# Four attention layers written out batch by batch in place of four two-batch loops

## What was changed

The loop goes. Own batches 3 to 12 are written out by the same `steps` that writes the others. The batch numbers are integers there, so each semaphore target and each address is a constant. The table `ORDER` is as before, and `steps` sorts by the place in it, which for a single layer is the order of the table. SP's stream is unchanged.

```diff
@@ -478,10 +477,8 @@
                         after[n, own]()
 
             def middle(n, do):
-                with eng.Fori(1, (B - 3) // 2) as i:
-                    for own in (1, 2):
-                        for what, u, whose in ORDER[n][kind]:
-                            do(what, u, i, own + AWAY[whose])
+                for own in range(3, B - 3):
+                    steps((n, do, own))
 
             for own in range(-2, 3):
                 steps((n1, do1, own))
```

## The computation

```
x = x + L0_xattn(norm(x), ctx)    # 8 heads of 64
x = x + L0_ffn(norm(x))           # causal attention (16 heads of 64, rope), then 31 experts, top 3
x = x + L1_xattn(norm(x), ctx)    # 16 heads of 8
x = x + L1_ffn(norm(x))           # causal attention (16 heads of 8, rope), then 8 experts, top 2
x = x + L2_xattn(norm(x), ctx)    # a linear layer
x = x + L2_ffn(norm(x))           # 32 experts, top 4, with a capacity
x = x + L3_xattn(norm(x), ctx)
x = x + L3_ffn(norm(x))           # quantized gate, up and down products
```

## The kernel as it stood

| | |
|---|---|
| Profiled execution: its own time | 1336.87 us |
| Its span from first to last instruction | 1335.1 us |
| Mean granted TensorE clock | 0.960 |
| PE busy | 1162.5 us (87%) |
| DVE busy | 998.1 us (75%) |
| ACT busy | 879.8 us (66%) |
| POOL busy | 561.0 us (42%) |
| Packets of the instruction queues | 83 (45 of q8, 38 of q14) |

### One profiled run, no edit

The page is one execution under the profiler, slowest core; times in us unless marked ns, Lnnn a source line. Parts: engine busy times, 40 slices in busy tenths (PEclk is TensorE's granted clock), DMA queues, the critical chain, the costliest instruction groups (busy, mean ns, idle before and its releaser), DMA issues.

```text
span 1335.1 us, 30739 instructions
## 1 busy us (share of the span) xinstructions
PE 1162.5 (87%) x10071; PEld 898.4 (67%) x10082; DVE 998.1 (75%) x2234; ACT 879.8 (66%) x2407; POOL 561.0 (42%) x670
## 2 busy tenths in 40 slices
PE   7888889999988999997888888888999989997814
PEld 4667777777766788885666777766788666666403
DVE  6666677676767899997777766766666787887687
ACT  4766466555664799995778777763566447775584
POOL 5710376666663222255222231132877417881100
PEclk8999999999998999997999999997999899998867
DMA  5230000000002566650000000003222027650001
GB/s 161 64 91 15 20 1 2 0 0 0 0 2 70 190 211 213 209 202 1 2 0 0 17 28 0 0 2 113 87 87 83 1 56 200 190 136 1 1 0 32
DMA packets 38823, 83.12 MB, mean 62 GB/s; under 512 B 6066, under 2 KB 19762, under 8 KB 38740
## 3 DMA queue, kind: packets, MB, share of 16 engines
q1 hardware_dynamic: 38740, 82.07, 19.9%
HBM read 80.40 MB, written 1.64 MB: 61 GB/s over the span
## 4 chain that ended last, share of the span: by engine, by line
PE 62%; ACT 15%; DVE 12%; issue 7%; POOL 2%; DMA 1%; DVEq 0%; ACTq 0%; SPq 0%; POOLq 0%
PE score_bank L1665 18%; ACT h_all L1099 11%; PE f_bank L1699 6%; PE score_bank L1524 5%; PE f_bank L1425 5%; PE turn_bank L1540 4%; PE turn_bank L1699 3%; PE out_bank L1580 3%; PE out_bank L1699 3%; PE out_bank L1549 2%; DVE top_score L2009 1%; PE f_bank L1450 1%; PE out_bank L1591 1%; PE f_bank L1457 1%; PE out_bank L1566 1%
## 5 line engine op out<-in xcount | busy, mean ns | idle before, releaser
L1099 ACT ACTIVATE h_all<-score_bank,top_score 128x128 f32<-128x128 f32 x896 | 276.5, 400 | 101.8 <-DVE top_score L2009 101.8
L1665 PE MATMUL score_bank<-parts 128*128 128x512 f32 x1040 | 298.4, 405 | 9.4 <-DVE h_parts L2215 6.6
L1665 PEld LDWEIGHTS score_bank<-parts 128*128 128x128 f32 x1040 | 193.9, 192 | 74.8 <-DVE h_parts L2215 17.8
L2009 DVE TENSOR_REDUCE top_score<-score_bank 128x4 f32<-128x512 f32 x224 | 143.0, 681 | 105.8 <-PE score_bank L1524 105.8
L2215 DVE TENSOR_TENSOR h_parts<-score_bank,h_parts 128x512 fp32r<-128x512 f32 x260 | 178.2, 685 | 2.3 <-ACT h_parts L1214 2.1
L1214 ACT ACTIVATE h_parts<-score_bank 128x512 fp32r<-128x512 f32 x260 | 155.5, 598 | 31.6 <-PE f_bank L1699 8.2
L781 POOL TENSOR_TENSOR small<-small,half_neg 128x4 f32<-128x4 f32 (+4 forms) x24 | 36.6, 1529 | 178.3 <-DVE small L1984 83.1
L1540 PE MATMUL turn_bank<-CF,h_all 128*128 128x128 f32 x512 | 82.3, 284 | 31.9 <-DVE work L2021 20.5
L1540 PEld LDWEIGHTS turn_bank<-CF,h_all 128*128 128x128 f32 x512 | 55.7, 142 | 58.3 <-DVE work L2021 17.2
L806 POOL TENSOR_TENSOR h_all<-h_all,prob_rec 128x512 f32<-128x512 f32 x64 | 66.5, 1047 | 64.1 <-DVE prob_rec L2013 63.9
L2187 DVE TENSOR_TENSOR score_bank<-work,score_bank 128x512 f32<-128x512 f32 x124 | 86.3, 696 | 8.5 <-ACT score_bank L1191 5.1
(11 more groups left out here) (418 smaller groups left out, 2651.8 us busy)
## 6 DMA issues: line engine op xcount, KB each, us to landing
work<-gates_l0m SPq DMA_DIRECT2D x62, 512.0 KB, 3.8
W0X<-gates_l2m SPq DMA_DIRECT2D x32, 256.0 KB, 3.8
CTX<-gates_l2m SPq DMA_DIRECT2D x32, 256.0 KB, 3.8
wset<-in_l0m SPq DMA_DIRECT2D x32, 128.5 KB, 3.5
W0X<-gates_l1m SPq DMA_DIRECT2D x8, 512.0 KB, 4.0
wset<-in_l1m SPq DMA_DIRECT2D x8, 384.0 KB, 4.5
CTX<-gates_l1m SPq DMA_DIRECT2D x6, 512.0 KB, 3.9
big<-in_w0f SPq DMA_DIRECT2D x4, 512.0 KB, 3.8
```

The costliest lines, as they stand in the source:

```text
L1099: last = act.activation(held[c][:, P * m:P * m + P], score_bank[c][:, P * m:P * m + P], ACT.Exp, bias=top_score[c][:, m:m + 1], **sums)
L1665: last = pe_.matmul(bk[:, :], wt, y[:, x], start=(part == 0), stop=(part == len(parts_of) - 1))
L2009: dve.tensor_reduce(top_score[c][:, :], split(score_bank[c][:, :], HEADS), AX_X, ALU.max, negate=True)\
```

## On the chip

The kernel now needs 1.0% less time.

The changed kernel takes 1324.88 us, the median of four runs (1321.66 to 1327.98). On the same chip the kernel before takes 1339.07 us (1336.23 to 1341.33). The ratio is 0.9895, with a 95% interval from 0.9864 to 0.9925: faster, by 14 us or 1.1%, which is little but clear of the scatter. The forecast was 1326.2 us. A later comparison gave 1325.48 against 1337.35 us, ratio 0.9902 (0.9867 to 0.9938), a difference of 11.9 us.

What follows compares the result with a forecast made beforehand. PE was taken to bound the kernel, with 62% of the chain of waits. Terms of 4.2 + 5.7 + 1.3 + 1.2 = 12.4 us gave 1324.5, or 1326.2 us against the median; range for 8 in 10: 1321 to 1331.5 us.

Steps and rivals of the forecast that it cites:

- The sum: Gain over the four loops l0x, l0f, l1x and l1f: 4.2 + 5.7 + 1.3 + 1.2 = 12.4 us.
- l0f, 5.7 predicted: l0f's loop: odd batches no longer lose `y_tok`'s port to POOL, register work goes, batch 3 gives 1.0; 5.7 us.
- l1x and l1f, 1.3 and 1.2 predicted: Loops of l1x and l1f: the loop's end costs, priced against batch 13; 1.3 and 1.2 us.
- l0x, 4.2 predicted: l0x's loop: four table loads go, 3.8 us, and five even batches give 0.4; together 4.2 us.
- Own 3 of l0x at nothing: Batch 3 of l0x, with the sine's two table loads, gains 0; bounds -0.3 and +0.9 us.
- The added code at nothing: Fetching written-out code, 28 or 29 more packets of q8, costs nothing; up to 35 us if not covered.
- Rival 2: Outside the loops, PE stands at each packet's end while code is fetched: 1361 us, slower; chance 3%.
- Rival 1: In l0f `y_tok` still loses the port: 1331.2 us, or about 1336 if all ten batches have it; chance 7%.
- Rival 3: Slow clock stretch at l1x's beginning grows by half, PE loses some 4 us: 1330 us; chance 5%.
- Rival 4: Odd batches' loss isn't the loop's; a buffer of one parity could be late: about 3.5 us gained, 1335 us; 3%.
- What would show it: Profile signs: one l0x load behind the sine, equal batches in l0x and l0f, short `y_tok`, some 73 q8 packets, no PE gaps.

Runs made afterwards that it cites:

- l0x_only: The kernel before with only l0x's loop written out on all four engines, the loops of l0f, l1x and l1f kept; 1334.01 us.
- l0f_only: The kernel before with only l0f's loop written out, the loops of the other three layers kept; 1328.98 us.

## Looking back

### Why the prediction was right, and where not

**The sum.** Predicted 12.4 us, measured 9.3 in the loops of the two profiled executions. The medians differ by 14.2 us, and by 11.9 in the later comparison. The 9.3 is itself low by chance: five profiled kernels keep the loop in l0x, four of them have the slow clock stretch, and the one on which the forecast was built has not. Like for like, with l0x's 2.9, the loops give 11.5 us. That the time was hit so closely is still part luck: l0x's term was too large, and stages whose code is the same scatter by as much as it was off. By layer:

**l0f, 5.7 predicted, 6.1 measured.** Every batch from own 4 on took 14.54 us, `y_tok` came 0.78 us behind the first scaling and took 0.34 us, as in batch 13. Own 3 lost exactly the 1.0 us put down for it. Shown from both sides: removed with the loop in place (5.0 us), put back without the loop (15.54 us). The prediction left 14.58 for the others; 14.54 is the 0.4 us.

**l1x and l1f, 1.3 and 1.2 predicted, 1.3 and 1.2 measured.** Batch 13 as the yardstick was exact.

**l0x, 4.2 predicted, 0.8 measured, 2.9 like for like.** This is the term that was mis-sized. The mechanism named in it holds: the table load was worth 0.86 us in each odd batch, as the loops with the dummy exp show, and batches 7 to 12 are at 7.97 us. Two costs came in beside it. First the clock, 1.0 us in own 3 and some 0.4 in own 4. Of the twelve profiled executions that have the sines in own 3, ten have this stretch, four with the loop in l0x among them, and take 11.2 to 12.0 us there; the two without it take 10.55 and 10.44, and the profile on which I priced own 3 was one of these. So this isn't the change's. Second POOL's long operations, 0.6 us in own 5 and 1.2 in own 6 (in four other traces with l0x written out 0.6 and 0.35). With POOL's operations held back these batches take 7.97 us, so the cause is shown. The collision isn't the written-out code's alone, for two traces of the loop have it in own 6, at 0.46 us, and the two with the dummy exp have none. What decides is the phase of `y_tok`, within a microsecond, against an engine with a stream of its own; the change moves it, and so does the slow clock stretch. 0.8 + 1.4 + 1.8 = 4.0, which closes on 4.2. Like for like (l0x_only against l0f_only) 1.3 us of the 4.2 are missing, 0.7 of them in own 3 and 4 and 0.6 behind those. The four loads at the 2.66 us of the Trainium skill's "ScalarE: Activation LUTs", "What ACT_TABLE_LOAD costs", would have made that 10.6 us; the runs bear out the load's 1.283 us alone.

The step that failed is the second port conflict that was not looked for. The prediction read the port for l0f only. POOL has no steps in l0x, and it was taken as if POOL had no work there, though the earlier trace rows has it 8.64 us busy in own 5 of the loop. A reading beside it is off too, though no term rests on it: PE's wait for `yT` isn't 1.04 us in each iteration but 2.37 us in own 3 and some 0.7 us in the four others.

By the Trainium skill, "SBUF — State Buffer", "Who interferes with whom", a DVE operation in a two-port mode or with two inputs in SBUF shares a pair of ports with GpSimd, and the first to issue keeps it for its whole instruction. `y_tok` at 2.39 us beside L944 agrees, as do its 1.20 us beside L942 at 49.44 and its 0.71 us beside the first scaling. But `y_tok` at 57.52 us in the kernel before took 0.34 us in the middle of another POOL TENSOR_SCALAR of L942 (55.91 to 58.75 us). The same two operations went both ways, and no run shows why.

**Own 3 of l0x at nothing.** Right: 10.44 us written out and without the slow stretch, against 10.55.

**The added code at nothing.** Right: 73 packets predicted, 75 came, and PE's idle time in l0f's batches is 0.4 us, that of batch 13. Rival 2 falls: the changed kernel fetches 15 packets of q8 in l0f's 146 us, against 3 in the loop, and its batches are as short as batch 13.

**The other rivals.** Rival 1 (`y_tok` still loses) did not come; the margin it was argued from is real, 0.87 us passes and 0.95 doesn't. Rival 3 (the clock takes it back) fell in its form: l1x's beginning is at 0.82 as before. Yet the clock is what moves whole executions by some 5 us in a stage, in both directions. Rival 4 fell with l0f's and l0x's odd batches.

**What would show it.** All signs came but one: l0x's batches were equal, at 7.97 us, from own 7 on only.

**Open.** Why the slow clock stretch in own 3 comes in most executions and not in some. Why `y_tok` at 57.52 us did not wait. Whether the loops with both repairs are as fast as the written-out code: their batches say 3.4 us slower, the medians 1.9 us faster.

### What to carry to other kernels

A batch of the same steps that is already written out prices a loop to 0.1 us; but look at what else runs beside the loop at that time, since a shift of 0.1 to 1 us against another engine's free-running stream makes collisions that weren't there. Of the 9 us in the loops some 7 had two causes that can be mended in the loop, a table load that an activation ahead of it saves and one step's place in the order; find these before writing code out. Thirteen runs of the kernel before on one chip span 14.7 us, so read a change of 1% by its stretches, in more than one trace of each kernel, and confirm it with timed rounds.

### What the runs showed of the hardware

- A `TENSOR_SCALAR` of 0.34 us on DVE took 2.39 us when it started 0.04 us behind a 128x1024 `TENSOR_TENSOR` on POOL, and 1.18 us when it started some 0.05 us ahead of a 128x512 one that stood right behind another (an estimate from the pair's 2.04 us and 1.04 us for one). PE lost 1.0 us of it in l0f. Once, at 57.52 us in the kernel before, it took its 0.34 us in the middle of a POOL `TENSOR_SCALAR`.
- A DVE scaling with two inputs took 2.19 instead of 0.69 us beside a POOL cast to bf16.
- A table load that a loop needs on entry alone is run in each iteration: five of 1.283 us, 0.86 us of PE's time in each of the later four. The next activation starts 0.01 us behind a load (41.33 + 1.28 to 42.62): no further cost is seen.
- A loop's end costs 0.26 to 0.35 us in l1x and l1f, and nothing that shows in l0x, where even batches with it and odd ones without take 8.04 us. What else a loop adds, by elimination register work, is 0.07 us a batch in l0x and 0.1 to 0.2 in l0f.
- With 30 more instruction packets of q8 (75 against 45) l0f's batches are at 14.54 us, as batch 13 is.
